# The border between an MLP stage and a selective scan, written out by hand

**Profiler page.** The page is one execution under the profiler, slowest core; times in us unless marked ns, Lnnn a source line. Parts: engine busy times, 40 slices in busy tenths (PEclk is TensorE's granted clock), DMA queues, the critical chain, the costliest instruction groups (busy, mean ns, idle before and its releaser), DMA issues. The chain is left out here.

```text
span 1797.9 us, 21465 instructions
## 1 busy us (share of the span) xinstructions
PE 1648.6 (92%) x6226; PEld 1099.8 (61%) x6226; DVE 1477.6 (82%) x2181; ACT 987.2 (55%) x2090; POOL 875.0 (49%) x668
## 2 busy tenths in 40 slices
PE   7999999999998879999999999999999999675886
PEld 3445444444546468777777777777687777442742
DVE  4778888778874389999999899999899998994545
ACT  3234334333434288787776786886786886551300
POOL 1111211121130187877677777777776777771111
PEclk9999999999999899999999999999999999998898
DMA  8001000000010310300301102103003003002201
GB/s 318 24 13 35 19 19 22 31 18 18 24 35 6 107 65 1 118 1 2 129 1 69 63 1 95 36 1 126 6 1 130 1 1 118 1 1 91 76 30 65
DMA packets 40005, 85.96 MB, mean 48 GB/s; under 512 B 8336, under 2 KB 9616, under 8 KB 39888
## 3 DMA queue, kind: packets, MB, share of 16 engines
q1 hardware_dynamic: 39888, 84.60, 13.5%
HBM read 71.75 MB, written 12.85 MB: 47 GB/s over the span
## 5 line engine op out<-in xcount | busy, mean ns | idle before, releaser
L1106 POOL TENSOR_TENSOR c_state<-c_dtx,c_B_all 128x1024 f32<-128x1024 f32 x256 | 599.4, 2358 | 91.5 <-PE c_y L1371 90.3
L1302 DVE TENSOR_TENSOR_SCAN c_decay<-c_decay,c_state 128x1024 f32<-128x1024 f32 x256 | 586.3, 2290 | 25.7 <-ACT c_decay L1169 11.2
L1371 PE MATMUL c_y<-c_state,c_ident 128*128 128x256 f32 x2048 | 491.4, 384 | 43.0 <-DVE c_state L1304 42.7
L1169 ACT ACTIVATE c_decay<-c_dt,c_A_neg 128x256 f32<-128x256 f32 x1024 | 426.3, 463 | 163.9 <-DVE c_state L1304 147.8
L1371 PEld LDWEIGHTS c_y<-c_state,c_ident 128*128 128x128 f32 x2048 | 386.9, 191 | 129.7 <-DVE c_state L1304 48.7
L1304 DVE TENSOR_TENSOR c_state<-c_decay,c_C_all 128x1024 f32<-128x1024 f32 x256 | 313.4, 1224 | 8.8
L1403 PE MATMUL c_front<-c_xnT,c_in_proj 128*128 128x256 f32 x992 | 239.0, 387 | 17.1 <-ACT c_xc L1232 15.9
L1403 PEld LDWEIGHTS c_front<-c_xnT,c_in_proj 128*128 128x128 f32 x992 | 184.3, 191 | 61.9 <-ACT c_xc L1232 21.1
L690 PE MATMUL a_down_bank<-a_w_down,a_actT 128*128 128x512 f32 x352 | 161.4, 608 | 4.5 <-ACT a_actT L601 4.5
L648 PE MATMUL a_mm<-a_w_gate,a_xnT 128*128 128x512 f32 (+1 forms) x384 | 153.3, 556 | 2.7 <-ACT a_xnT L548 1.4
L648 PE MATMUL a_mm<-a_w_up,a_xnT 128*128 128x512 f32 (+1 forms) x384 | 155.1, 554 | 0.0
(11 more groups left out here) (252 smaller groups left out, 1830.0 us busy)
## 6 DMA issues: line engine op xcount, KB each, us to landing
c_B_all<-bc_rows SPq DMA_DIRECT2D x32, 512.0 KB, 8.1
c_C_all<-bc_rows SPq DMA_DIRECT2D x32, 512.0 KB, 9.0
a_x_in<-x SPq DMA_DIRECT2D x16, 256.0 KB, 2.7
c_in_proj<-in_proj SPq DMA_DIRECT2D x2, 2048.0 KB, 15.5
a_x_res<-x SPq DMA_DIRECT2D x16, 256.0 KB, 2.7
x_after_router<-a_x_out SPq DMA_DIRECT2D x16, 256.0 KB, 2.1
c_x_in<-x_after_router SPq DMA_DIRECT2D x8, 512.0 KB, 4.1
c_x_res<-x_after_router SPq DMA_DIRECT2D x8, 512.0 KB, 3.8
```

The costliest lines, as they stand in the source:

```text
L1106: X.tensor_tensor(state[:, g, :].rearrange("p (n l) -> p n l", n=GN), a, B_all[:, parity, g * GN:(g + 1) * GN, :], ALU.mult).then_inc(inpu ...
L1169: last = A.activation(decay[g % 2][:, n, :], dt[:, j % 2, :], ACT.Exp, scale=A_neg[:, j, g * GN + n:g * GN + n + 1])
L1302: V.tensor_tensor_scan(hidden, hidden, state[:, g, :], 0.0, ALU.mult, ALU.add).then_inc(scanned, 1)
L1371: last = T_.matmul(y_bank[j % 2][:, 0:L], ident[:], state[:, g, n * L:(n + 1) * L], start=(g == 0 and n == 0), stop=(g == G - 1 and n == G ...
```

**Timings so far.**

| | before |
|---|---|
| time, median of 3 | 1802.76 us |
| profiled execution, its own time | 1799.67 us |
| its span | 1797.9 us |
| granted TensorE clock, mean | 0.978 |
| TensorE busy | 1648.6 us (92%) |
| VectorE busy | 1477.6 us (82%) |
| ScalarE busy | 987.2 us (55%) |
| GpSimd busy | 875.0 us (49%) |

**Reference program.**

```python
# x = 8 batches, 256 rows, 512 wide; norm = layer norm over the last axis
# layer 1: MLP with the smaller half of silu(gate) dropped in each row (I = 1376)
s = silu(x @ w_gate.T); s[the I//2 smallest of |s| in each row] = 0
x = x + norm((s * (x @ w_up.T)) @ w_down.T)            # input normed
# layer 2: router over 64 experts, the best 8 kept
scores = softmax(norm(x) @ router_weight.T + router_bias)
w = scores where among the 8 best of the row, else 0
x = x + norm(norm(x) * w.sum(-1) + w @ expert_bias)
# layer 3: selective scan, D = 1024 channels, N = 16 states
xs, z = split(norm(x) @ in_proj_w)
xc = silu(conv4(xs) + conv_b)                          # along the 256 rows
dt_r, B, C = rmsnorm of the parts of xc @ x_proj_w.T   # 32, 16, 16 wide
dt = softplus(dt_r @ dt_proj_w.T + dt_bias)
h[t] = exp(dt[t] * A) * h[t-1] + dt[t] * B[t] * xc[t]; y[t] = sum_n h[t] * C[t]
x = x + norm(((y + D * xc) * silu(z)) @ out_proj_w.T)
# layer 4: linear layer with 8 gated low-rank experts
```

**Modification.** The last steps of the MLP pipeline (from the search of the last tile on) are taken out of `steps` and written out as a function `drain` for each engine, in which the work of the last four tiles and the slots of the first batch's front stand in a new order; the last down projection stands ahead of the fourth x and conv pair, with four small pieces of TensorE work between its transposes and its matmuls. A table `CUTS` says which slots stand at which place. The norm of the first batch's rows begins at the end of a step one earlier. The z projections of the first batch move to its last two front slots and to the first slots of the scan itself. The rows of the second batch are loaded before the B and C rows of the first, and the four B and C groups of the first batch are loaded pair by pair, each after the one before has landed.

```diff
@@ -214,7 +214,9 @@
     x_ready = sem("x_ready")
     dve_order = sem("dve_order")
     pace = sem("pace")
-    SPAN = (-2, 5, (TILES - 8) // 2, TILES + 2)
+
+    SPAN = (-2, 5, (TILES - 8) // 2, TILES - 2)
+    at_last = [Tile(None, TILES - 1 - k) for k in range(4)]
     assert TILES % 2 == 0 and TILES >= 10
 
     def sync(sp, aside):
@@ -270,7 +272,22 @@
             for place in ("second", "third", "last"):
                 aside(tile(0), place)
 
+        def drain():
+            last, second, third, fourth = at_last
+            load_res(last)
+            store_x(fourth)
+            for place in range(3):
+                aside(last, place)
+            store_x(third)
+            for place in range(3, 5):
+                aside(last, place)
+            store_x(second)
+            for place in range(5, 8):
+                aside(last, place)
+            store_x(last)
+
         steps(sp, step, *SPAN)
+        drain()
 
     def gpsimd(pool, aside):
 
...
 
+        def drain():
+            last, second, third, fourth = at_last
+            aside(last, 0)
+            gate_up(last)
+            inverse_roots(TILES + 2)
+            add_mix(fourth)
+            inverse_root_mid(second)
+            inverse_roots(TILES + 3)
+            add_mix(third)
+            inverse_roots(TILES + 4)
+            inverse_root_mid(last)
+            inverse_roots(TILES + 5)
+            add_mix(second)
+            for place in range(1, 7):
+                aside(last, place)
+            inverse_roots(TILES + 6)
+            add_mix(last)
+            aside(last, 7)
+
         steps(pool, step, *SPAN)
+        drain()
 
     def vector(dve, aside):
         after, along, settle, restart = in_order(dve, dve_order)
@@ -537,7 +574,77 @@
             aside(now, "last")
             restart()
 
+        def variances():
+            after(V.tensor_scalar(var_eps[:, 0:3], mean_var[:, 0:3, 1], LN_EPS, None, ALU.add))
+            dve.sem_inc(vars_ready, 1)
+
+        def roots(n):
+            dve.wait_ge(rstds_ready, n)
+            dve.sem_inc(pace, 1)
+
+        def norm_mix(t):
+            wait(dve, x_ready, t.n)
+            dve.sem_inc(pace, 1)
+            apply(mix_normed[:], mix[:], MIX)
+            dve.sem_inc(mix_normed_ready, 1)
+
+        def down_ready(t):
+            dve.wait_ge(down_done, t.n + 1)
+            dve.sem_inc(pace, 1)
+
+        def drain():
+            last, second, third, fourth = at_last
+            aside(last, 0)
+            search(last)
+            make_mix(fourth)
+            down_ready(second)
+            statistics((MIX, mix[:]), (DOWN, down_bank[:, 0:H]))
+            variances()
+            shift_logits(third)
+            roots(TILES + 2)
+            norm_mix(fourth)
+            residual(second)
+            for place in range(1, 3):
+                aside(last, place)
+            activate(last)
+            second_norm(second)
+            choose(third)
+
+            make_mix(third)
+            statistics((MIX, mix[:]))
+            variances()
+            shift_logits(second)
+            roots(TILES + 3)
+            norm_mix(third)
+            choose(second)
+
+            down_ready(last)
+            statistics((DOWN, down_bank[:, 0:H]))
+            variances()
+            roots(TILES + 4)
+            residual(last)
+            make_mix(second)
+            second_norm(last)
+            statistics((MIX, mix[:]))
+            variances()
+            shift_logits(last)
+            roots(TILES + 5)
+            norm_mix(second)
+            choose(last)
+            for place in range(3, 6):
+                aside(last, place)
+
+            make_mix(last)
+            statistics((MIX, mix[:]))
+            variances()
+            aside(last, 6)
+            roots(TILES + 6)
+            norm_mix(last)
+            aside(last, 7)
+            restart()
+
         steps(dve, step, *SPAN)
+        drain()
 
     def scalar(act_eng, aside):
         A = nc.scalar
@@ -592,10 +699,11 @@
                 A.activation(probs[:], logits[:], ACT.Exp, bias=neg_max[:], accum_out=prob_sum[:])\
                     .then_inc(probs_ready, 1)
 
-        def move_actT(t):
+        def move_actT(t, rounds=range(NR)):
             if t.below(TILES):
                 wait(act_eng, down_done, t.n)
-                for r, blocks in enumerate(ROUNDS):
+                for r in rounds:
+                    blocks = ROUNDS[r]
                     act_eng.wait_ge(actT_done, t.n * NR + r + 1)
                     src = tp[(t.parity * NR + r) % 2][:, 0:len(blocks) * P]
                     A.copy(actT[:, blocks[0]:blocks[-1] + 1, :], src.rearrange("p (c n) -> p c n", n=P))\
@@ -620,7 +728,30 @@
             move_xnT(tile(2))
             aside(tile(0), "last")
 
+        def drain():
+            last, second, third, _ = at_last
+            move_xn2T(third)
+            aside(last, 0)
+            aside(last, 1)
+            exponentials(third)
+            aside(last, 2)
+            move_actT(last, range(2))
+            move_xn2T(second)
+            move_denseT(third)
+            exponentials(second)
+            move_actT(last, range(2, NR))
+            move_denseT(second)
+            aside(last, 3)
+            move_xn2T(last)
+            aside(last, 4)
+            exponentials(last)
+            aside(last, 5)
+            move_denseT(last)
+            aside(last, 6)
+            aside(last, 7)
+
         steps(act_eng, step, *SPAN)
+        drain()
 
     def tensor(pe, aside):
         T_ = nc.tensor
@@ -668,7 +799,7 @@
                                      start=(c == 0), stop=(c == HC - 1))
                 last.then_inc(logits_done, 1)
 
-        def turn_act_and_down(t):
+        def turn_act_and_down(t, between=lambda: None):
 
             def turn_act(r):
                 wait(pe, actT_copied, t.n * NR + r - 1)
@@ -681,6 +812,7 @@
                 pe.wait_ge(act_ready, t.n + 1)
                 turn_act(0)
                 turn_act(1)
+                between()
                 if not t.looped and t.n == 0:
                     pe.wait_ge(down_in, 32)
                 wait(pe, down_read, t.n)
@@ -730,7 +862,35 @@
             mix_experts(tile(-2))
             aside(tile(0), "last")
 
+        def drain():
+            last, second, third, _ = at_last
+            turn_x2(third)
+            aside(last, 0)
+            route(third)
+            aside(last, 1)
+            count_open(last)
+            aside(last, 2)
+            def small_ones():
+                turn_x2(second)
+                turn_dense(third)
+                mix_experts(third)
+                route(second)
+
+            turn_act_and_down(last, small_ones)
+            turn_dense(second)
+            mix_experts(second)
+            aside(last, 3)
+            turn_x2(last)
+            aside(last, 4)
+            route(last)
+            aside(last, 5)
+            turn_dense(last)
+            mix_experts(last)
+            aside(last, 6)
+            aside(last, 7)
+
         steps(pe, step, *SPAN)
+        drain()
 
     class Stage:
         pass
@@ -912,30 +1072,51 @@
 
 
 
-    EARLY = {(-1, "last"): range(0, 2), (0, "first"): range(2, 12), (0, "second"): range(12, 20),
-             (1, "second"): range(20, 24), (1, "last"): range(24, 26), (2, "second"): range(26, 28),
-             (2, "last"): range(28, 29)}
-    LATE = range(29, SLOTS)
-    assert sorted(slot for slots in EARLY.values() for slot in slots) == list(range(LATE[0]))
+    CUTS = (2, 4, 11, 16, 19, 20, 22, 26, 29)
+
+    def early(name_of, place):
+        first, end = (0, CUTS[0]) if place == "last" else (CUTS[place], CUTS[place + 1])
+        ends = 1 if name_of == "act" else 0
+        return range(first + ends if first else 0, end + ends)
+
+
+
+    OWN_Z = {"pe": ({30: (0,), 31: (1,)}, {0: (2,), 1: (3,)}), "act": ({31: (0,)}, {0: (1,), 1: (2,), 2: (3,)})}
+
+    def own_z(name_of, ahead, slot):
+        pairs = OWN_Z[name_of][0 if ahead else 1].get(slot, ()) if name_of in OWN_Z else ()
+        halves = ("own_z_first", "own_z") if name_of == "pe" else ("own_z",)
+        return [(name, i) for i in pairs for name in halves]
+
+    ALL = range(SLOTS)
 
     class Batches:
 
         def __init__(self, name_of, eng, main, tasks, set_up=lambda: None):
             self.name_of, self.eng, self.main, self.tasks, self.set_up = name_of, eng, main, tasks, set_up
 
-        def one(self, at, parity, previous, itself, following, slots=range(SLOTS)):
+        def one(self, at, parity, previous, itself, following, slots=ALL, late_z=False):
             name_of, main, tasks = self.name_of, self.main, self.tasks
             before, now, after = ((at(d), (parity + d) % 2) for d in (-1, 0, 1))
             for slot in slots:
                 ahead = slot + AHEAD[name_of]
                 if itself if ahead < SLOTS else following:
                     main(now if ahead < SLOTS else after, ahead % SLOTS // G, ahead % G)
```

(51 more changed lines are left out.)

**Estimate beforehand.** The prediction took a chain through all engines, from the last MLP tiles to the first scan, as the bound, with no engine full. 10 minus 3 gave about 7.5 us saved: 1795 us, between 1787 and 1802.

**After the run.** The edit hardly moved the run time (-0.37%).

| | before | after |
|---|---|---|
| time, median of 13 and 13 runs | 1802.50 us | 1795.61 us |
| ratio after to before, 95% interval | | 0.9963 (0.9955 to 0.9972) |
| profiled execution, its own span | 1797.9 us | 1792.5 us |
| TensorE busy | 1648.6 us | 1650.7 us |
| granted clock, mean over the span | 0.978 | 0.976 |

The ratio stands for 6.7 us less (5.0 to 8.1 us). The changed kernel, timed again beside other runs of before, came to 0.9975 (0.9960 to 0.9991): faster again, by 1.6 to 7.2 us.

A forecast was written before the change was run, and what follows sets the result against it.

The forecast's parts named there:

- No engine is full, a chain sets the pace, and what the border gives up comes off the end.: Last MLP tiles to first scan: a chain through all engines limits; the scan stage behind has no slack, so savings last.
- The last activation is turned before the fourth pair, 7.9 us sooner.: End of the MLP on TensorE: last tile's activation turned ahead of the fourth x and conv pair, 7.9 us sooner than 583.10.
- VectorE's wait of 19.98 us: Before the change, VectorE stands 20 us after the last activation's turning, then begins the third-last tile's mix at 596.15 us.
- some 5 us: Last down projection on TensorE: small matmuls put into it take back some 5 us of the 7.9 us.
- two z pairs between the rows and the dt matmul: First batch's front on TensorE: two z pairs leave the space between the B, C and dt rows and the dt matmul.
- The last sum near 618 us: End of the MLP: last row sum near 618 us instead of 629.80, then no longer the limit.
- the rows of B, C and dt 3 us later, near 613.5 us: First batch's front: fourth pair behind the down projection makes these rows some 3 us later, near 613.5; they now limit.
- the first scan at 623 to 626 us, 8 to 10 us sooner.: Start of the scan stage: with storing and loading the first B group, first scan at 623 to 626 us, 8 to 10 sooner.
- Waiting for each pair costs some 2 us, z work in the first batch perhaps another: 3 us given back.: First batch's scans: pairwise group loads cost some 2 us in the first slots, moved z work perhaps another one.
- The sum: Whole kernel: 10 minus 3, about 7.5 us saved.
- The way to the other side: First batch: B and C loads over 6 us each, rows held to 620 us, time near 1808 us; chance of slower 0.08.

**Why the prediction came out, with two errors that cancel.**

**The main cause.** The measured 6.7 us come from the border. From a common mark at the end of the last full step of the MLP to the fourteenth scan the kernel took 142.4 us before and 135.0 us after (135.3 in a second trace), and from there to the last scan nothing changes (6.8 to 7.6 us sooner). By undoing parts, up to the fourteenth scan: with only the new order of the last steps 2.6 us are won; with the norm of the first rows a step sooner and the loads pair by pair added, 6.6 us; with the z projections of the first batch (four pairs of channel blocks, the z pairs) moved behind the dt matmul as well 7.1 to 7.4. The norm put back alone costs 3.8 to 4.1 us, the loads issued in one go again cost nothing (0.3 to 0.6 us sooner). So the largest single part is the norm a step sooner, about 4 of the 7 us, and the new order is 2.6. Each variant has one trace, and what the norm would give by itself in the kernel before was not run. In TensorE's account most of the gain is idle time, 27.2 us before and 21.0 to 22.0 after.

**"No engine is full, a chain sets the pace, and what the border gives up comes off the end."** Right up to the last scan. In the traces the last layer then took 173.6 and 174.6 us instead of 170.3; in the variants it took anything from 170.4 to 174.7 us, and the length goes with the granted clock: of the eight traces (before, after twice, five variants) three had a clock of 0.88 or 0.89 there and took 170.3 to 170.8 us, five had 0.85 to 0.87 and took 173.4 to 174.7 us, both traces of the changed kernel among them. Whether the changed kernel makes the lower clock more frequent was not settled.

**"The last activation is turned before the fourth pair, 7.9 us sooner."** Mis-sized, and this is the first failed step: it was 16.9 us sooner in the first pair of traces, 14.8 us by the common mark. The prediction gave the norm a step sooner no term at all. (VectorE's wait of 19.98 us, which it puts behind this turning, began at 576.2 us, ahead of it.) With only the new order the last activation was turned 9.3 us sooner; the norm is the other 5.5. It starts the first x projection 3.6 us sooner than before, since ScalarE's table load and scaling no longer stand ahead of the turning. With the norm back in its place TensorE waits 2.58 us for the scaled rows and has a granted clock of 0.83 between 540 and 560 us, as before, where the changed kernel has 1.00. The changed kernel has a fall of its own, to 0.83 between 560 and 580 us, so that up to the end of the last down projection its clock is 0.93, against 0.94 before and 0.88 with the norm put back. Of small matmuls put in "some 5 us" were forecast; from the last activation's turning to the down projection's start it took 8.4 us instead of 1.4, so 7.0 us, with a silu and two table loads on ScalarE ahead of the copies. The prediction also put two z pairs between the rows and the dt matmul. Before there was one, and the dt matmul stood at 616.87 us behind it:

```profile
611.03 3.69 PE L1403 MATMUL c_front<-c_xnT,c_in_proj 128*128 128x256 f32 x16 [0.47 <-DVEq L1326]
```

**"The last sum near 618 us", "the rows of B, C and dt 3 us later, near 613.5 us", "the first scan at 623 to 626 us, 8 to 10 us sooner."** The order of the three was right: the rows and the dt hold the first scan, not the last sum, though by 0.8 us only (the sum ended at 610.11 us, and GpSimd began the dt at 610.92). The times were 608.85, 607.16 and 615.53 us. The rows came 1.1 us sooner from the mark, not 3 us later, and the first scan 15.2 to 16.0 us sooner.

**"Waiting for each pair costs some 2 us, z work in the first batch perhaps another: 3 us given back."** This is the second failed step: from the first scan to the fourteenth 8.6 us were given back (8.1 in the second trace of the same kernel). Of the 8.6, 4.2 stand between the first and fourth scan, where GpSimd waits for B (up to 3.7 us at a time, 4.6 in the second trace). The other 4.5 stand between the fifth and the fourteenth: silu(z), with two table loads of 1.28 us around it, holds the copy that TensorE waits 4.9 us for and the decays that the seventh and tenth scans wait for.

Undoing parts gives another split. With only the new order, so with the loads in one go and the z pairs in the front slots, 3.8 us were given back already by the fifth scan, and the forecast had no term for them. With the loads alone issued in one go the fifth scan came 2.9 to 3.9 us sooner, and by the tenth 0.3 to 0.6 us were left of it, as the chain behind silu(z) held the scans up instead. With the z pairs alone back in the front slots the first scan came 4.8 to 5.7 us later and the fourteenth 0.5 to 0.9 us: moving them, forecast to cost perhaps 1 us, cost 4.3 to 4.8 us behind the first scan. What silu(z) costs with the z pairs left where they are was not run.

**The sum.** 10 less 3 was 7, forecast as 7.5; measured 6.7 us (5.0 to 8.1). By the traces it was 15 to 16 less 8 to 9. Both terms were too small by 5 to 6 us. In part they cancel for a reason: moving the z pairs brought the first scan forward by 4.8 to 5.7 us and cost 4.3 to 4.8 us behind it, so it enters both. The rest was luck: the norm, worth about 4 us, was missing from the gain, and the 3.8 us that are given back with the new order alone were missing from the loss.

**The way to the other side**, a program that gets slower because a late fourth pair holds up the rows to 620 us, didn't come: the rows were ready by 607.6 us. A form of it was seen when the last down projection was put back behind the fourth pair: 1812.65 us, 1.0037 of before.

**What to carry to other kernels.**

At a border between two stages, don't judge a change by when the next stage's first instruction starts: a start can be brought forward by pushing work behind it (here 16 us sooner at the first scan, 7 us at the fourteenth). Count from a mark just ahead of the change to a point behind which the kernels keep one pace. Look first for the short preparation that stands on the path just ahead of the busiest engine, such as a norm whose input has long been there; here it was worth about 4 us, more than the reordering around it. And ask of each table load on ScalarE which copy stands behind it in the queue.

**What the runs showed of the hardware.**

- A wait of TensorE can cost more than its length. With the norm late, a wait of 2.58 us stood in a window of 20 us with a granted clock of 0.83, where the kernel without that wait had 1.00. Up to the end of the last down projection TensorE was then idle for 2.5 us more and, with the same work, busy for 2.5 us more (44.86 instead of 42.37). A wait of 4.92 us was followed by 0.58 and 0.74 in two windows of 5 us.
- The table load took 1.28 us each time, as in the Trainium skill ("ScalarE: Activation LUTs", section "What ACT_TABLE_LOAD costs"), which gives about 1283 ns. It gives another 1.38 us of drain for each switch. The trace shows no such gap: the load started at 637.48 us, silu at 638.78, the next load at 640.70 (silu took 1.91 us) and the copy behind it at 642.00 us. Here a switch costs 1.3 us.
- One group of B or C (512 KB, spread to 128 partitions) landed 3.5 to 5.5 us after its issue when the loads of B and C went pair by pair (3.6 to 6.5 in the second trace), and 3.5 to 9.7 us after it when all eight were in flight (4.2 to 11.8 in the kernel before); GpSimd waited 0.35 and 0.51 us for the first B in the one order and 0.38 us in the other.
- The same program reached the common mark at 537.2 and at 540.1 us in two traces. In the first its first 24 matmuls, which begin as the gate weights land, started at 9.54 us and took 11.06 us, in the second they started at 10.06 us and took 12.24 us. Another 1.2 us came between 258 and 295 us, with a granted clock of 1.00 in the first and 0.98 in the second from 200 to 300 us.
